# TensorE's programs for the experts and the shared network, written out in place of loops

## What was changed

Both walks of TensorE are replaced by plain loops of the program that writes the kernel, so all steps are written out. Other engines keep their walks. `estep` itself is the same, with r = i % 24 as before.

```diff
-            ewalk(pe, estep)
+
+            for i in range(MT + 6):
+                estep(i, i % BODY)
@@
             turn_xn3(0)
-            swalk(pe, sstep)
+            for b in range(B + 1):
+                sstep(b, b % 2)
```

## The program it belongs to

```python
x = x + xattn(layernorm(x), ctx, top_k=32, Wq, bq, Wk, bk, Wv, bv, Wo, bo)
xf = layernorm(x)                                   # 8192 rows of 256
shared = silu(xf @ Sg) * (xf @ Su) @ Sd             # FS = 256
probs = softmax(xf @ Wr); top 2 of 16 -> cw
for e in range(16):
    y += cw[:, e] * (silu(xf @ Wg[e]) * (xf @ Wu[e]) @ Wd[e])   # F = 128
x = x + y + shared
```

## Where the time went without the edit

| | us |
|---|---|
| median of three timed runs | 1588.69 (1584.44 to 1589.04) |
| profiled execution, its own time | 1583.62 |
| its span | 1581.9 |
| TensorE busy | 1478.5 (93%) |
| VectorE busy | 1269.9 (80%) |
| ScalarE, GpSimd busy | 840.2, 822.0 |

### Profiler output for the unedited kernel

How to read it: one execution, slowest core, us unless ns; L and a number is a source line. 1 busy time by engine, 2 the same in 40 slices (tenths; PEclk the granted TensorE clock), 3 DMA queues, 4 the chain that set the end, 5 groups by cost and what they waited for, 6 DMA issues and landing times.

```text
span 1581.9 us, 31982 instructions
## 1 busy us (share of the span) xinstructions
PE 1478.5 (93%) x8981; PEld 1183.9 (75%) x8982; DVE 1269.9 (80%) x2103; ACT 840.2 (53%) x1609; POOL 822.0 (52%) x1219
## 2 busy tenths in 40 slices
PE   6799999999999999999999999997479999999997
PEld 4477778778787777877778787786379999956664
DVE  0999999999999999999999999997333333358887
ACT  3456666666666666666666566654145555521211
POOL 3234355556555564555645556544644444457675
PEclk9899999999999999999999999998689999999999
DMA  5001102022020210202102021020655555434444
GB/s 170 1 1 56 48 15 76 21 63 73 18 76 18 66 65 22 79 15 69 53 30 83 14 69 40 30 80 21 187 166 169 165 163 163 145 97 133 146 135 147
DMA packets 111585, 126.04 MB, mean 80 GB/s; under 512 B 10296, under 2 KB 103279, under 8 KB 111471
## 3 DMA queue, kind: packets, MB, share of 16 engines
q1 hardware_dynamic: 77230, 71.08, 14.8%
q0 software_dynamic: 12352, 33.59, 6.9%
q10 hardware_dynamic: 21888, 19.93, 3.7%
HBM read 78.42 MB, written 46.14 MB: 79 GB/s over the span
## 4 chain that ended last, share of the span: by engine, by line
PE 49%; issue 26%; DVE 16%; POOL 3%; ACT 2%; POOLq 1%; DVEq 1%; DMA 1%; SPq 0%; ACTq 0%
PE scoreP L1201 21%; PE pvP L1291 9%; PE outP L1201 5%; DVE work L1021 5%; PE turnP L1201 5%; PE pvP L1201 3%; DVE work L1032 3%; PE turnP L1244 3%; DVE best L1027 2%; DVE work L984 2%; PE turnP L1421 2%; PE turnP L1285 2%; POOLq L637 1%; POOL xn L639 1%; POOL expert_in L558 1%
## 5 line engine op out<-in xcount | busy, mean ns | idle before, releaser
L1291 PE MATMUL pvP<-probT,mem 128*128 128x128 f32 (+1 forms) x3328 | 428.2, 277 | 0.0
L1291 PEld LDWEIGHTS pvP<-probT,mem 128*128 128x128 f32 (+1 forms) x3328 | 406.2, 193 | 3.9 <-ACT probT L774 0.2
L1201 PE MATMUL scoreP<-memT,qT 128*128 128x512 f32 (+1 forms) x1024 | 356.0, 500 | 1.7 <-ACT work L751 1.7
L1027 DVE MAX8 best<-work 128x8 f32<-128x1601 f32 x192 | 349.7, 1822 | 9.4 <-DVE work L1021 3.0
L567 POOL TENSOR_TENSOR work<-work 128x1024 f32<-128x1024 f32 (+1 forms) x128 | 220.3, 1742 | 218.7 <-ACT work L785 217.1
L1201 PEld LDWEIGHTS scoreP<-memT,qT 128*128 128x128 f32 x1024 | 188.8, 189 | 146.4 <-issue 122.9
L1032 DVE MATCH_REPLACE8 work<-best,work 128x1601 f32<-128x1601 f32 x128 | 231.8, 1811 | 0.3 <-issue 0.3
L774 ACT ACTIVATE probT<-turnP 128x512 f32<-128x512 f32 (+1 forms) x256 | 124.7, 514 | 146.2 <-PE turnP L1285 146.2
L1201 PEld LDWEIGHTS scoreP<-qT,xn 128*128 128x128 f32 x1152 | 152.3, 194 | 13.4 <-DVE xnT L1111 5.6
L1108 DVE SCALAR_TENSOR_TENSOR xnT<-xnT,scoreP 128x128 f32<-128x128 f32 x144 | 41.5, 288 | 148.7 <-ACT xnT L841 148.7
L660 POOL DMA_INDIRECT work<-expert_out,gidx x128 | 126.0, 984 | 63.4 <-issue 43.7
(11 more groups left out here) (167 smaller groups left out, 2192.0 us busy)
## 6 DMA issues: line engine op xcount, KB each, us to landing
mem<-in_ctx_dram SPq DMA_DIRECT2D x16, 1536.0 KB
mem<-expert_in SPq DMA_DIRECT2D x144, 128.0 KB, 2.0
expert_out<-work ACTq DMA_DIRECT2D x144, 128.0 KB, 1.7
res<-in_x_dram SPq DMA_DIRECT2D x16, 512.0 KB, 7.1
out_dram<-res SPq DMA_DIRECT2D x15, 512.0 KB, 3.2
expert_in<-xn,slot_i POOLq DMA_INDIRECT x128, 2.4
memT<-in_L_ffn_Wd_dram SPq DMA_DIRECT2D x2, 1024.0 KB, 8.4
work<-expert_out,gidx POOLq DMA_INDIRECT x128, 2.8
```

Source lines behind the costliest of these rows:

```text
L1027: nc.vector.max(b8, rest[:, q, :]).then_inc(s_topk, 1)
L1201: mm = pe.matmul(to, lhsT, rhs, start=(n == 0), stop=(n == len(terms) - 1))
L1291: mm = pe.matmul(pvP[:, h * P:(h + 1) * P], mem[0:rows(c), mq, c, h * P:(h + 1) * P], probT[0:rows(c), c, :], start=(c == 0), stop=(c == S ...
```

## Measured

New time over old: 0.996, so close to no change.

| | kernel before | changed kernel |
|---|---|---|
| median (lowest to highest), us | 1584.63 (1581.20 to 1589.39), 10 runs | 1578.42 (1576.82 to 1584.48), 10 runs |
| ratio, 95% interval | 1 | 0.996 (0.9943 to 0.9976) |
| profiled execution, span, us | 1583.62, 1581.9 | 1578.31, 1576.6 |
| gate product of step 4 to that of step 145, us | 225.84 | 220.77 |
| from there to the end of the span, us | 195.3 | 194.4 |

The changed kernel is faster, by 6.2 us between the medians (3.8 to 9.0 by the interval) where 6.8 were forecast. That the new time stands at 1578.4 and not at the 1581.9 of the forecast has little to do with the change: the forecast started from a median of three runs, 1588.69, and ten runs put the kernel before at 1584.63.

The account below looks back on a forecast made before the run. TensorE's matmuls set the experts' pace; 8.57 us are lost, mostly at crossings, to its sequencer. Left after: 5 x 0.2 + 0.2 + 0.6 = 1.8, so 1588.69 - 6.8 = 1581.9 us; range 1576 to 1588.

Parts of the forecast that it names:

- What bounds the kernel: Experts on TensorE: matmuls set 1.5425 us a step; 8.57 us lost, mostly at loop crossings waiting for its own sequencer.
- Branches: TensorE's expert loop: branch and register instructions go, saving 0.23 us at entry, 0.49 at each of four back edges, 0.23 at exit.
- What stays: Head of every 24th expert step: the expert number's load stays, leaving the gate product 0.55 us after the down product, 0.12 late.
- the shared network: Batches behind the experts: nothing won, the branch being hidden under queued products; 0.5 us at each of three edges if not.
- the end: Last stretch: everything behind the experts, gathers too, starts from their end, so the experts' gain reaches the kernel's end.
- q8: Instruction queue: a sign to look for in the profile after was some 20 packets behind 1155 us.
- 0.2 us per crossing: Loss left at each of five crossings inside the experts: gate product 0.12 us late plus 0.1 for an idle array, rounded.
- its counterpart at the exit: Leaving the experts' former loop at step 144: the same 0.2 us loss was forecast to remain.
- Small delays inside the bodies: Expert steps between crossings: 0.6 us still lost, at the rate of steps 4 to 23, which lose 0.09 us.
- The load at the crossing costs as much as ever: Rival at expert crossings: each keeps the entry's price, 1.8 us won, 1586.9; chance 0.24 with an unnamed like loss.
- Fetching the longer program: Rival on instruction fetch: 12 added packets at 0.26 us take back 3.1 us, 1585.0; chance 0.12, half of it slower.
- GpSimd becomes the bound: Rival in expert weight staging: 17 edges of 0.09 us show, 5.3 us won, 1583.4; included in the forecast's 0.64.

Follow-up runs that it names:

- twelve heads more: Changed kernel with the head (forget the expert numbers, load one) at every 8th step instead of every 24th; step 4 to step 145 took 224.04 us, against 220.77.

## Review

### Why the prediction came out as it did

*What bounds the kernel: right.* The pace is 1.54 us and the matmuls set it: with load and register operations out of the way 141 steps run within 0.7 us of the 217.27 that the pace gives.

*"Branches", "What stays", the shared network, the end: right in kind.* No branch is left, the shared network gained nothing, q8 carried 22 packets where some 20 were said, and everything behind the experts moved with them.

*The term that was mis-sized is "0.2 us per crossing"*, with its counterpart at the exit. Measured are 0.33 to 0.53 us per crossing inside, 2.3 in all where 1.0 stood, and 0.40 at the exit where 0.2 stood. Two things are in it. First, I let the load start when the down product starts. In the trace it cannot start sooner than TensorE's wait for ScalarE's copy-out lets it, which puts the gate product 0.65 us behind the down product and not 0.55. With ScalarE written out, the 0.54 us at step 72 are nearly the 0.55 that I worked out, and the crossings inside cost 0.14 to 0.24 us each, which is the 0.2: the term holds for a kernel in which ScalarE has no register operations either. The entry, whose copy-out still comes from ScalarE's written-out steps, had 0.51 in the changed kernel already. Second, I looked at TensorE's sequencer alone. The others keep their loops, which close at the same steps, and ScalarE's head makes its copy late by 0.2 us. In the looped program TensorE was itself late enough to hide that (with the shared network alone written out, step 74 follows step 73 by 1.54 us); when it was no longer, this became a wait of 0.16 us, two steps behind each of the five crossings. It goes with ScalarE's loop and stays when the load goes, so its cause is shown.

*"Small delays inside the bodies", 0.6 us:* 0.83. I took the rate of the first 20 steps, which do not hold step 35. The most of that is ScalarE's too: the 0.26 at step 35 and the 0.07 at steps 59, 83, 107 and 131 went with its loop.

Together 3.5 us were still lost instead of 1.8, which makes the 5.1 us won out of the forecast 6.8. The median's 6.2 us lie between, and its interval holds both, so the whole time could not have told the two apart; that it came close to 6.8 is luck. The forecast of 1581.9 us was 3.5 too high because its starting point was 4.1 too high.

*The rivals.* (1) "The load at the crossing costs as much as ever" is refuted at its price of 1.8 us, but it had a grain of truth: it spoke of something else that the head waits for, and there was something. (2) "Fetching the longer program": with 17 packets in the experts, 0.7 us lost in all leave at most 0.04 us each, and the 0.26 us on which its price rested (step 35) went with ScalarE's loop while the packets stayed. That straight code is streamed with its crossings mostly hidden, as the Trainium skill (Runtime: NRT & Kernel Launch, Instruction fetch mechanics) says, agrees with that. (3) "GpSimd becomes the bound": its loop of 8 was kept in the kernel that came within 0.7 us of the pace, so its edges never show.

*What the prediction missed without a loss:* it laid most of a back edge's price on the branch and the waits and called the load's part what stays. The run with the loops kept shows that taking out the load alone gives 4.2 of the 8.6 us. At a back edge that is 0.91 us (1.49 to 0.58), more than the load's own rows make (0.30, 0.15 and 0.02 us and three gaps of 0.06, an estimate of 0.65); where the rest comes from is not shown.

### What to carry to other kernels

A loop's edge cost TensorE here what its sequencer did there beyond the work that it had queued, whatever the instructions were. Moving the load of a number (0.30 us and its follow-ups) one step ahead gained 4.2 us with the loop kept, nearly as much as the 5.1 us of writing the program out. Add up the sequencer's rows between the last wait that can hold them and the instruction that is late; and where one engine's edge is removed, look at which other engine has its own edge at the same step, because it was hidden behind the first. Writing the program out on the engine that bounds and on the one it waits for, with the load moved ahead, took the experts to within 0.4% of their pace; on the others it did nothing that these runs could tell.

### What was not expected of the hardware

A compare-and-branch costs very different times by engine. On TensorE's sequencer it takes 76 ns where it is not taken and 211 to 214 where it is (median); on ScalarE, in the changed kernel, all five passes of the same loop take 40 to 54 ns:

```profile
L364 ACTq COMPARE_BRANCH  x5: 40/45/54, 1230.7 to 1381.0; - x5
```

The Trainium skill (Advanced Engine Details and Errata, Control Flow Timing) puts it at some 108 ns; the trace shows twice that on the one engine and half on the other, and the measured numbers decide.

A large part of the spread between executions is made in the first 25 us. Eight products of 256 columns, ahead of all loops and the same in every kernel, in the kernel before and then in the one with all engines written out, and the window from 24 to 32 us:

```profile
14.37 1.97 PE L1201 MATMUL turnP<-work 128*128 128x256 f32 x8
...
24.00:32.00 8.00, 7.45 (x28) 3.76 (x26) 0.00 (x0) 3.41 (x6) 6.03 (x10) 0.83 0.00 0
```

```profile
15.99 3.76 PE L1200 MATMUL turnP<-work 128*128 128x256 f32 x8
...
24.00:32.00 8.00, 5.37 (x12) 3.08 (x13) 0.00 (x0) 3.00 (x6) 5.63 (x3) 0.57 0.00 0
```

They take 1.97 us in the one and 3.76 in the other, and the granted clock just behind is 0.83 and 0.57; by 34 us the second is 5.2 us behind, and at 1097 us it is still 5.0 behind. At step 4 only 2.7 of that are left (1163.43 against 1160.75), so the start is not all of the spread. The late start came with looped programs of TensorE (loops kept, load ahead) and with written-out ones (twelve heads more), and the same kernel showed both: with ScalarE written out too, its first run had the early one and its second the late one. An edit worth 2 us in the experts is therefore seen in the trace of its stretch and hardly in the whole time: against the changed kernel's ratio of 0.996 (0.9943 to 0.9976) the best of the others, 0.9934 (0.9919 to 0.9949), still overlaps it. That it is faster as a whole is likely by 2.8 us less in the experts, but these runs do not settle it.
